# First attention of a two-block kernel: separate banks for first and second scores, output projections in groups, half of the key and query rounding on GpSimd

## The diff under test

First scores take banks 3 and 4 and second scores banks 5 and 6, alternating by row group, so that two of a batch's four scores are in flight; first scores wait for maxima and no longer for exponentials. The first two maxima of the next batch stand right behind the query operand, and the sums of a batch are cut in two parts around the next batch's second scores. Normalisation comes one batch later, with two buffers. Output projections are one of four batches, one of two and two of one. The eight parts of the second half ("units") are copied whole by ScalarE and rounded and summed by GpSimd; the skip sums go the same way. The selection copy and the diagonals stand behind the last normalisation. There are fewer keep_warm matmuls. After the change TensorE waits for all eight units ahead of batch 4's first scores, inside batch 3's turn.

```diff
-        rz = sb("rz", [128, SEQ])
-        newton = sb("newton", [128, SEQ])
+        rz = sb("rz", [128, 2, SEQ])
+        newton = sb("newton", [128, 2, SEQ])
...
-        def mo_bank(b):
-
-            return 7 if b < PER_HALF - 1 else 2
+        def SPREAD(b):
+
+            return bank[0 if b < BATCH - 1 else 5][:, 0:SEQ]
+
+        def score_bank(r):
+
+            return bank[3 + r % 2]
+
+        def prob_bank(r):
+
+            return bank[5 + r % 2]
+
+        OUTPUTS = {0: (4, 2), 4: (2, 2), 6: (1, 3), 7: (1, 1)}
...
-                if earlier:
+                if n > FIRST_PARTS:
+                    pe.wait_ge(unit_read, n - FIRST_PARTS)
+                elif earlier:
...
-                if r == 0 and b % PER_HALF == 0:
-                    pe.wait_ge(part_done, FIRST_PARTS * (b // PER_HALF + 1))
-                if b >= 1:
-                    pe.wait_ge(exp_done, 4 * (b - 1) + r + 1)
+                if r == 0 and b == 0:
+                    pe.wait_ge(part_done, FIRST_PARTS)
+                if r == 0 and b == PER_HALF:
+                    pe.wait_ge(unit_done, len(PARTS) - FIRST_PARTS)
+                if r >= 2:
+                    pe.wait_ge(mx_done, 4 * b + r - 1)
+                elif b >= 1:
+                    pe.wait_ge(mx_done, 4 * (b - 1) + r + 3)
                 rows = slice(32 * r, 32 * r + 8)
                 for G in range(GROUPS):
-                    m = mm(bank[3 + r][:, 128 * G:128 * (G + 1)], qhl[rows, G, SEQ * b:SEQ * (b + 1)],
+                    m = mm(score_bank(r)[:, 128 * G:128 * (G + 1)], qhl[rows, G, SEQ * b:SEQ * (b + 1)],
                            kop[rows, G, SEQ * b:SEQ * (b + 1)], tile_position=(32 * r, 0))
                 m.then_inc(s1_mm, 1)
+
+            def second_scores(b, r):
+
+                if r >= 2:
+                    pe.wait_ge(exp_done, 4 * b + r - 1)
+                elif b >= 1:
+                    pe.wait_ge(exp_done, 4 * (b - 1) + r + 3)
+                rows = slice(32 * r, 32 * r + 32)
+                for G in range(GROUPS):
+                    m = mm(prob_bank(r)[:, 128 * G:128 * (G + 1)], kop[rows, G, SEQ * b:SEQ * (b + 1)],
+                           qop[rows, b % 2, 128 * G:128 * (G + 1)], tile_position=(32 * r, 0))
+                m.then_inc(s2_mm, 1)
 
...
-            keep_warm(8, bank[1])
+            keep_warm(5, bank[1])
             minus_max(0)
+            first_scores(1, 0)
+            first_scores(1, 1)
             part(FIRST_PARTS + 1)
-            keep_warm(1, bank[3])
+            keep_warm(1, bank[5])
             for b in range(BATCH):
                 pe.wait_ge(q_done, b + 1)
-                for r in range(4):
-
-                    rows = slice(32 * r, 32 * r + 32)
-                    for G in range(GROUPS):
-                        m = mm(bank[3 + r][:, 128 * G:128 * (G + 1)], kop[rows, G, SEQ * b:SEQ * (b + 1)],
-                               qop[rows, b % 2, 128 * G:128 * (G + 1)], tile_position=(32 * r, 0))
-                    m.then_inc(s2_mm, 1)
-
-                if b == 1:
-                    pe.wait_ge(demod_done, 1)
-                if b >= 1:
-                    spread_sums(b - 1)
-                keep_warm(1 if b else 4, bank[1])
-                if b + 1 < BATCH:
+                second_scores(b, 0)
+                second_scores(b, 1)
+                if b + 1 == PER_HALF:
                     first_scores(b + 1, 0)
                     first_scores(b + 1, 1)
-                if b >= 2:
-                    output_projection(b - 2)
+                if b == 0:
+                    keep_warm(2, bank[1])
                 if b + 1 < BATCH:
                     first_scores(b + 1, 2)
                     first_scores(b + 1, 3)
+                second_scores(b, 2)
+                if b >= 1:
+                    sums(b - 1, 2)
+                    sums(b - 1, 3)
+                else:
+                    keep_warm(2, bank[1])
+                second_scores(b, 3)
                 if b + 1 < PER_HALF:
                     part(FIRST_PARTS + 2 * b + 2)
                 elif b + 1 == PER_HALF:
                     skips(0)
-                elif b == BATCH - 1:
-                    pe.wait_ge(exp_done, 4 * b + 2)
-                    for t in range(4):
-                        logits(0, t)
-                if b == 0:
-                    pe.wait_ge(v_done, 1)
-                if 2 <= b <= PER_HALF:
-                    pe.wait_ge(mo_done, b - 1)
-                pe.wait_ge(exp_done, 4 * (b + 1))
+                elif b == BATCH - 2:
+                    output_projection(0)
+                if b + 1 < BATCH:
+                    keep_warm(2, bank[1])
+                    minus_max(b + 1)
+                    if b + 2 < BATCH and b + 2 != PER_HALF:
+                        first_scores(b + 2, 0)
+                        first_scores(b + 2, 1)
+                    sums(b, 0)
+                    sums(b, 1)
+                    if b == 1:
+                        pe.wait_ge(demod_done, 1)
+                    if b >= 1:
+                        spread_sums(b - 1)
+                    if b + 1 < PER_HALF:
+                        part(FIRST_PARTS + 2 * b + 3)
+                    elif b + 1 == PER_HALF:
+                        skips(1)
+                    keep_warm(1, bank[5])
+            last = BATCH - 1
+            spread_sums(last - 1)
+            output_projection(PER_HALF)
+            pe.wait_ge(av_read, last)
+            for r in range(4):
+                pe.wait_ge(exp_done, 4 * last + r + 1)
                 for G in range(GROUPS):
-                    sums(b, G)
-                    if b + 1 < BATCH and G == MAX_AFTER:
-                        keep_warm(2 if b < PER_HALF else 3, bank[1])
-                        minus_max(b + 1)
-                    if G == MAX_AFTER + 1:
-                        if b + 1 < PER_HALF:
-                            part(FIRST_PARTS + 2 * b + 3)
-                        elif b + 1 == PER_HALF:
-                            skips(1)
-                if b + 1 < BATCH:
-                    keep_warm(1 if b < PER_HALF else 2, bank[3])
-            spread_sums(BATCH - 1)
-            output_projection(BATCH - 2)
+                    sums_of(last, G, r)
+            spread_sums(last)
+            for t in range(PER_HALF):
+                logits(0, t)
+            output_projection(last - 1)
             logits(0, 4)
             logits(0, 5)
-            keep_warm(3, bank[3])
-            logits(0, BATCH - 2)
-            output_projection(BATCH - 1)
-            keep_warm(2, bank[3])
-            logits(0, BATCH - 1)
+            logits(0, last - 1)
+            keep_warm(1, bank[6])
+            output_projection(last)
+            keep_warm(2, bank[6])
+            logits(0, last)
...
+            def unit_copy(i):
+
+                act.wait_ge(part_mm, FIRST_PARTS + i + 1)
+                if i >= 2:
+                    act.wait_ge(unit_done, i - 1)
+                activate(whole[:, i % 2, :], bank[PART_BANK[FIRST_PARTS + i]][:], ACT.Copy).then_inc(unit_read, 1)
+
+            def skip_copy(half):
+
+                act.wait_ge(hs_mm, half + 1)
+                activate(xhs[:, half * HALF:(half + 1) * HALF], bank[2][:], ACT.Copy).then_inc(hs_read, 1)
+
+            for n in range(FIRST_PARTS):
                 part_high(n)
+            unit_copy(0)
...
-                    part_high(FIRST_PARTS + 2 * b + 1)
-                if b >= 1:
-                    read_values(b - 1)
+                    unit_copy(2 * b + 1)
+                elif b == PER_HALF:
+                    skip_copy(0)
                 for r in range(4):
                     act.wait_ge(s2_mm, 4 * b + r + 1)
                     if b >= 2 and r == 0:
                         act.wait_ge(av_mm, b - 1)
-                    activate(probs[:, b % 2, r, :], bank[3 + r][:], ACT.Exp,
+                    activate(probs[:, b % 2, r, :], prob_bank(r)[:], ACT.Exp,
                              scale=float(KPH) ** -0.5).then_inc(exp_done, 1)
+                    if b >= 1 and r == (2 if b < BATCH - 1 else 1):
+                        read_values(b - 1)
                 if b + 1 < PER_HALF:
-                    part_high(FIRST_PARTS + 2 * b + 2)
-                if b >= 2:
-                    first_output(b - 2)
+                    unit_copy(2 * b + 2)
+                elif b == PER_HALF:
+                    skip_copy(1)
+                if b == BATCH - 2:
+                    first_output(0)
                 if b >= 1:
                     inverse_sums(b - 1)
             read_values(BATCH - 1)
+            first_output(PER_HALF)
...
+            def maximum_of(b, r):
+
+                dve.wait_ge(s1_mm, 4 * b + r + 1)
+                if b >= 2 and r == 0:
+                    dve.wait_ge(negm_mm, b - 1)
+                v.tensor_reduce(negm[:, b % 2, :, 32 * r + 16:32 * r + 17],
+                                score_bank(r)[:].rearrange("p (g t) -> p g t", g=GROUPS),
```

(128 more changed lines are left out.)

5 lines of the change are left out of this document (removed).

## The computation

```python
Q = (hs @ q_w + q_b).reshape(B, S, H, HD).transpose(0, 2, 1, 3)
K = (hs @ k_w + k_b).reshape(B, S, H, KPH).transpose(0, 2, 1, 3)
V = (hs @ v_w + v_b).reshape(B, S, H, KPH).transpose(0, 2, 1, 3)
scores = jnp.einsum('bhsk,bhtk->bhst', Q[..., :KPH], K) / math.sqrt(KPH)
attn = jax.nn.softmax(scores, axis=-1)
ao = jnp.einsum('bhst,bhtv->bhsv', attn, V)
ao = ao.transpose(0, 2, 1, 3).reshape(B, S, H * KPH)
ao = jnp.concatenate([ao, jnp.zeros((B, S, D - LAT), ao.dtype)], axis=-1)
mla_out = ao @ o_w + o_b
probs = jax.nn.softmax(mla_out @ router_w + router_b, axis=-1)
...
return hs + 0.3 * moe_out
```

## The kernel as it stood

| | |
|---|---|
| time, median of 3 runs | 287.89 us (285.32 to 289.06) |
| profiled execution, its time and span | 284.71 us, 282.9 us |
| granted TensorE clock, mean | 0.934 of full speed |
| busy share | PE 86%, DVE 73%, ACT 62%, POOL 38% |
| the chain that ended last | PE 68%, DVE 17%, ACT 7%, issue 4%, DMA 3% |
| first attention, 30 to 80 us, DVE busy | 8.40, 8.52, 7.54, 7.38 and 8.73 of each 10 us |
| the same, POOL busy | 0 |

### Profiler output for the unedited kernel

One profiled execution on the slowest core, in us unless ns is written; L12 is line 12 of the kernel. 1 busy time (PEld: TensorE's weight loads), 2 busy tenths in 40 slices (PEclk: granted clock), 3 DMA queues, 4 the chain that ended last, 5 costly groups with the idle time before them and its releaser, 6 DMA issues.

```text
span 282.9 us, 4415 instructions
## 1 busy us (share of the span) xinstructions
PE 244.7 (86%) x1546; PEld 181.5 (64%) x1546; DVE 205.9 (73%) x364; ACT 174.9 (62%) x348; POOL 107.1 (38%) x79
## 2 busy tenths in 40 slices
PE   7684989899986989999960876899899999999993
PEld 2372544455563758888640876787588888888882
DVE  5099897787866788766798999959756665566564
ACT  1034646556556758999716435667577888778881
POOL 5088000000000048584469787400284484473110
PEclk9756899999999799999996678999999999999999
DMA  7823100000000039401004000000294211000001
GB/s 172 282 76 111 41 0 2 3 0 2 2 2 0 0 78 386 138 16 58 0 12 140 0 0 1 2 0 2 56 370 173 74 20 58 0 0 3 0 0 74
DMA packets 5059, 16.67 MB, mean 59 GB/s; under 512 B 589, under 2 KB 589, under 8 KB 4973
## 3 DMA queue, kind: packets, MB, share of 16 engines
q1 hardware_dynamic: 5038, 16.40, 18.2%
HBM read 15.81 MB, written 0.59 MB: 58 GB/s over the span
## 4 chain that ended last, share of the span: by engine, by line
PE 68%; DVE 17%; ACT 7%; issue 4%; DMA 3%; DVEq 0%
PE bank L307 67%; DMA early<-in_cond_pack 3%; ACT probs L664 3%; DVE early L1156 2%; DVE g_lo L1116 1%; ACT g_hi L664 1%; DVE val L1165 1%; DVE negm L969 1%; DVE total L1186 1%; ACT bank L664 1%; DVE bank L1171 1%; DVE cbs L1125 1%; ACT early L664 1%; ACT val L664 1%; DVE urep L960 1%
## 5 line engine op out<-in xcount | busy, mean ns | idle before, releaser
L1116 DVE TENSOR_TENSOR g_lo<-bank,g_hi 128x512 fp32r<-128x512 f32 x96 | 66.1, 690 | 40.1 <-ACT bank L664 38.4
L1269 POOL TENSOR_TENSOR x<-x,weighted 128x512 f32<-128x512 f32 x26 | 33.6, 1291 | 65.3 <-DVE weighted L1103 33.8
L664 ACT ACTIVATE g_hi<-bank 128x512 fp32r<-128x512 f32 x64 | 38.3, 598 | 18.8 <-PE bank L307 18.7
L307 PE MATMUL bank<-g_hi,w_hi 128*128 128x512 f32 x96 | 38.6, 402 | 3.7 <-DVE g_lo L1116 3.0
L307 PE MATMUL bank<-mo_hi,w_hi 128*128 128x512 f32 x96 | 38.6, 402 | 0.4 <-DVE mo_lo L944 0.4
L664 ACT ACTIVATE bank<-bank 128x512 f32<-128x512 f32 x64 | 38.0, 594 | 0.0
L307 PE MATMUL bank<-g_hi,w_lo 128*128 128x512 f32 x96 | 37.9, 395 | 0.0
L307 PE MATMUL bank<-g_lo,w_hi 128*128 128x512 f32 x96 | 37.9, 395 | 0.0
L307 PE MATMUL bank<-mo_hi,w_lo 128*128 128x512 f32 x96 | 37.7, 392 | 0.0
L307 PE MATMUL bank<-mo_lo,w_hi 128*128 128x512 f32 x96 | 37.7, 392 | 0.0
L1269 POOL TENSOR_TENSOR x<-xhs,weighted 128x512 f32<-128x512 f32 x2 | 2.6, 1291 | 74.9 <-DVE weighted L1100 74.9
(11 more groups left out here) (161 smaller groups left out, 416.8 us busy)
## 6 DMA issues: line engine op xcount, KB each, us to landing
raw<-in_w_layer SPq DMA_DIRECT2D x8, 512.0 KB, 3.6
probs<-comb_rows SPq DMA_DIRECT2D x7, 512.0 KB, 5.2
val<-comb_rows SPq DMA_DIRECT2D x6, 512.0 KB, 8.0
raw<-in_w_layer SPq DMA_DIRECT2D x8, 256.0 KB, 2.7
early<-in_cond_pack SPq DMA_DIRECT2D x1, 1145.6 KB
xT<-in_x_t SPq DMA_DIRECT2D x1, 512.0 KB, 10.3
out_t<-x SPq DMA_DIRECT2D x2, 256.0 KB, 2.0
const<-in_const_pack SPq DMA_DIRECT2D x1, 469.0 KB, 11.0
```

The source lines that it names most:

```text
L307: return nc.tensor.matmul(dst, lhs, rhs, start=start, stop=stop, **kw)
L664: return nc.scalar.activation(dst, src, func, **kw)
L1116: v.tensor_tensor(g_lo[:, c % 3, :], bank[1 + c % 3][:], g_hi[:, c % 3, :].bitcast(F32), ALU.subtract).then_inc(lo_done, 1)
L1269: p.tensor_tensor(x1[:, tokens], before[:, tokens], weighted[:, j % 2, :], ALU.add).then_inc(acc_done, 1)
```

## Expected

Bound by a loop through several engines, no single one: seven periods, 42.2 us, become 3 x 5.1 + 7.5 + 3 x 4.6 = 36.6 us; start gains 0.6, tail loses 0.6, net 5.6 us: 282.3 us, range 278.5 to 287.0.

## Timing with the edit

New time over old: 1.0498, so slower.

The changed kernel took 299.66 us (median of 5, 298.75 to 310.03) against 287.89 us: 1.0498 times the time before, 95% interval 1.0461 to 1.0535. Ratios here compare only the faster executions of both kernels (so 1.0498 is not the quotient of the two medians) and leave out a slower kind, two of the five here, the first profiled one of 308.95 us among them. A second trace of the same kernel, of an execution of 299.37 us (span 297.6 us, mean granted clock 0.878 against 0.934), is read first.

A forecast was written before the change was run, and what follows sets the result against it.

The forecast's parts named there:

- the GpSimd unit: Second half's units on GpSimd: a one-input step (0.61 us as the cast), a two-input one (1.29 us), with handovers about 2.1 us.
- the late periods: Last three attention periods, without key and query work on TensorE: estimated at 4.6 us each.
- the tail: Behind the last normalisation: selection copy and diagonals (1.65 us), before inside a wait, now cost the routing sum about 0.6 us.
- the slower side: GpSimd needs 3.5 us or more per unit, three periods become 7 us, TensorE's clock drops: about 290 us; over 2% slower 0.08.
- The fillers dropped by the change: TensorE, busy 9.53 of 10 us partly with filler, loses some three of six filler matmuls per batch.
- The period at full clock: Attention loop: 6.03 us per period becomes 5.1 us with key and query work on TensorE, 4.6 us without.
- the period from batch 3 to 4: TensorE waits for the last unit ahead of batch 4's first scores; this period becomes about 7.5 us.
- the whole delay: Last unit holds TensorE ahead of batch 4's first scores until some 3.5 us after batch 3's query operand.
- The start: Ahead of the first query operand, VectorE's unit goes: 0.6 us less.

## Review

### Why the prediction was wrong

The forecast was 282.3 us, about 2% faster, with a range of 278.5 to 287.0; the kernel took 299.66 us, 1.050 times the time before. The main cause is TensorE's clock. In a trace of 299.37 us it is 1.2 instead of 2.4 GHz from 58 to 92 us of the span, where the kernel before had 2.4 GHz in the same stretch, and the last three of the attention's seven periods (from one batch's query operand to the next one's) take 26.4 us. With matmuls of zeros in TensorE's waits and nothing else changed, the clock stayed full there, these three took 17.6 us, and the time went from 1.050 to 1.017 times that of before: about two thirds of the loss. The rest, and the gain that did not come, lie in two terms of the sum, the GpSimd unit and the late periods, and in the tail.

- **The clock was left out of the sum.** It stood only in the sentence on the slower side, tied to GpSimd units of 3.5 us and priced at 290 us. Three traces show what TensorE did before it fell: it stood still for 3.8 us (fall at 58 us); it had two waits of 0.78 and 0.21 us and was busy 1.02 of 2 us (34 us, in an execution of 308.95 us); with the long wait filled it was busy 5.22 of 7.80 us with waits of 0.65 to 1.28 us (67.8 us). The second does not stand alone: the trace of 299.37 us has the same two waits, was busy 1.01 of 2 us around them, and kept the full clock. Once down, the clock stayed down for 34 us, through a loop in which TensorE was busy 28.3 of 32 us with a short wait or two in every period. It came back at 92 us, behind 5 us without a gap; in another trace of the new order TensorE was busy from 36 to 48 us without a gap and the clock stayed at half. What makes it fall behind short waits, and what brings it back, was not settled. The Trainium skill, TensorE: Matmul & The Clock Gate, "A second HAM failure mode: psum-queue depth-cycling", tells of a kernel that cycles through PSUM banks, in which brief idle times between groups of matmuls come often enough to make the clock go up and down. The trace with the long wait filled agrees in that the clock fell behind waits of at most 1.28 us; it differs in that the clock then stayed at half for 20 us instead of going up and down.

- **The fillers dropped by the change** had been counted as free time for TensorE. In the kernel before TensorE was busy 9.53 of 10 us, as matmuls of zeros stood in the very places where it waited. The new order has other waits and zeros in other places. Filling five places took the time from 1.050 to 1.017 times that of before; filling only the long wait and the first batch's gaps gave 1.033, and there the clock fell at 67.8 us. With the second half's key and query parts back on VectorE, and so without GpSimd in the loop, the kernel took 305.3 us, with a clock at half from 26 to 103 us but for 4 us in its trace. So the loss is not the one long wait; which of the shorter waits it takes was not isolated.

- **The period at full clock** was estimated at 5.1 us with key and query matmuls in it. It measured 4.97, 4.98 and 5.41 us (before, these three periods were 5.6 to 7.1 us). This step was right, and so was its reason, that the next batch's first scores need not wait for exponentials; waits of 0.2 and 0.6 us for exponentials, ahead of second scores, are left in two of the three. Without key and query matmuls 4.6 us was estimated, and this term was mis-sized: with the clock held it measured 5.1 to 6.4 us, 3.75 us more over three periods. The three took 17.55 us against 17.31 us in the kernel before, so the new order gained nothing in them at full clock either. TensorE was busy 17.37 of the 17.55 us, partly with zeros, and how much of the miss is those is open.

- **GpSimd's time per unit was mis-sized**: a unit (one 128x512 part of the second half's keys or queries, rounded and summed on GpSimd) was 2.1 us in the sum and took 2.97 us on the chip. I took the one-input step for a cast (0.61 us); with a per-partition factor and a 16-bit output it took 1.56 us. Two units per batch then need 5.94 us where a period has 5.0. GpSimd fell behind, the last unit came at 58.99 us, TensorE stood 5.08 us for it, and the period from batch 3 to 4 was 13.06 us and not 7.5 (11.20 us with the clock held). With one of GpSimd's two steps left out it was 8.62 us, and the last unit came 3.33 us behind batch 3's operand instead of 6.78 us. So 3.45 us of the delay come of GpSimd's rate, and the rest of the place where that unit's matmul is issued. The forecast had 3.5 us for the whole delay; that 3.33 us is near to it is partly luck, as this unit takes GpSimd 1.16 us and the forecast's took 2.1 us. At 2.1 us the delay would have been about 4.3 us, an estimate from these figures.

- **The start** was put at 0.6 us less, as VectorE makes one part less ahead of the first operand. The first operand came 0.7 us later than before. Why was not found.

- **The tail** was put at 0.6 us more and measured 2.5 us more (11.57 against 9.08 us from the last query operand to the routing; 11.44 us in a trace with full clock throughout this stretch). Part is the selection copy and the diagonals, as forecast, though the 1.65 us in the forecast is the diagonals alone and the copy takes another 0.67 us. A larger part is the last batch's weighted sums. They are 32 matmuls, first in the kernel before; then, at the same clock, in the kernel with the filled waits and the shorter GpSimd unit, where the first line is 16 matmuls of the batch before the last, which keep the old order:

```profile
81.91 1.08 PE L307 MATMUL bank<-probs,val 128*32 128x128 f32 x32
```

```profile
80.61 0.64 PE L321 MATMUL bank<-probs,val 128*32 128x128 f32 x16
...
82.50 2.46 PE L321 MATMUL bank<-probs,val 128*32 128x128 f32 x32
```

The exponentials had ended at 82.57 us, so the 2.46 us are matmuls. Before, each matmul goes to another quarter of the output partitions than the last; now four to the same quarter stand behind each other. That this order is what costs 1.4 us was read from the traces alone.

Added up for the trace of 299.37 us against the one before, 14.7 us of span: start 0.7, loop 12.6, tail 2.5, the rest -1.1. Of the loop, 10.7 is the difference to the kernel whose clock was held. The other 1.9 stay at full clock: there the first three periods gain 3.4 us, the long one loses 5.1, and the last three lose 0.2.

### What to carry to other kernels

When a change moves work between engines on a kernel whose matmuls are small, list TensorE's waits in the new order and how much of each window it is busy, before you sum durations: here three periods took 26.4 us at half clock and 17.6 us at full clock. Fill matmuls belong to the waits that they cover; when the order changes, place them anew and read the granted clock of each stretch. An engine that takes over work needs its own rate for that very form of instruction, checked against the period it must keep.

### What the runs showed of the hardware that was not expected

- GpSimd's multiply of 128x512 f32 by a per-partition factor into f16 took 1.56 us, more than its two-input add of the same size into f16 (1.16 us) and 2.6 times its f32 cast (0.61 us).
- The clock stayed at half for long under high load: for 34 us, with TensorE busy 28.3 of the last 32, and for 40 us at 37.7 of 40 us, 12 of them without a gap, in the kernel with 12 matmuls of zeros at the wait.
- The same waits of 0.78 and 0.21 us went with a fall of the clock in one execution of the changed kernel and with none in another.
- Thirty-two fp32 matmuls of 32 output partitions took 2.46 us when four in a row went to the same partitions, and 1.08 us when neighbours went to different ones (in traces of two kernels; no run changed the order alone).
